# Head-mixing attention: the row maximum taken in two halves of 512 keys

## The edit

The logits' semaphore is raised once more, after the first 512 keys. VectorE waits for that and takes the maximum of the first bank, then waits for the second and takes its maximum into a new tile; the scaling takes the smaller of the two negated maxima and multiplies it by the scale.

```diff
             def row_max(n, slot):
+                dve.wait_ge(half_done, made(n))
+                nc.vector.tensor_reduce(top[:, slot:slot + 1], psL[:, slot % 2, 0:512], AX_X, ALU.max, negate=True).then_inc(top_done, 1)
                 dve.wait_ge(logits_done, made(n))
-                nc.vector.tensor_reduce(top[:, slot:slot + 1], psL[:, slot % 2, :], AX_X, ALU.max, negate=True).then_inc(top_done, 1)
+                nc.vector.tensor_reduce(top2[:, slot:slot + 1], psL[:, slot % 2, 512:1024], AX_X, ALU.max, negate=True).then_inc(top2_done, 1)
                 dve.wait_ge(top_done, made(n))
-                nc.vector.tensor_scalar(nmax[:, slot:slot + 1], top[:, slot:slot + 1], iscale[:, 0:1], None, ALU.mult).then_inc(max_done, 1)
+                dve.wait_ge(top2_done, made(n))
+                nc.vector.scalar_tensor_tensor(nmax[:, slot:slot + 1], top[:, slot:slot + 1], top2[:, slot:slot + 1], iscale[:, 0:1],
+                                               ALU.min, ALU.mult).then_inc(max_done, 1)
...
                         for left, right in ((q_hi, k_hi), (q_hi, k_lo), (q_lo, k_hi)):
                             last = nc.tensor.matmul(psL[:, slot % 2, keys], left[:, slot, c, :], right[:, c, keys], start=k == 0, stop=k == 5)
                             k += 1
-                last.then_inc(logits_done, 1)
+                    last.then_inc(logits_done if half else half_done, 1)
```

More of the change, by code:

```diff
@@ L446, in talking_heads @@
         top = sb("top", [P, SLOTS])
+        top2 = sb("top2", [P, SLOTS])
         nmax = sb("nmax", [P, SLOTS])
@@ L530, in talking_heads @@
         q_built = sem("q_built")
+        half_done = sem("half_done")
         logits_done = sem("logits_done")
         top_done = sem("top_done")
+        top2_done = sem("top2_done")
         max_done = sem("max_done")
@@ L623, in _ @@
         def _(dve):
-            for sem_ in (q_hi_done, top_done, max_done, sum_scaled, rsum_done, p_lo_done):
+            for sem_ in (q_hi_done, top_done, top2_done, max_done, sum_scaled, rsum_done, p_lo_done):
                 dve.sem_inc(sem_, SLOTS)
@@ L998, in _ @@
             pe.sem_inc(logits_done, SLOTS)
+            pe.sem_inc(half_done, SLOTS)
             pe.sem_inc(mixed_done, 2 * SLOTS)
```

## The program it belongs to

```python
logits = jnp.einsum('bhid,bhjd->bhij', q, k) * SCALE
logits = jnp.einsum('bhij,gh->bgij', logits, Wpre)
attn = jax.nn.softmax(logits, axis=-1)
attn = jnp.einsum('bhij,gh->bgij', attn, Wpost)
out = jnp.einsum('bhij,bhjd->bhid', attn, v)
```

## Where the time went without the edit

| What | Value |
|---|---|
| median of the three runs | 3672.54 us |
| profiled execution, its own time | 3668.97 us |
| span in the trace | 3667.2 us |
| TensorE busy | 3207.7 us (87%) |
| VectorE busy | 2436.3 us (66%) |
| ScalarE busy | 2072.6 us (57%) |
| from 1450 to 1780 us (330 us): TensorE, VectorE, ScalarE busy | 312.91, 245.36, 233.69 us |
| granted TensorE clock in that stretch | 1.00 |

### One profiled run, no edit

One profiled execution on the slowest core, in us unless ns is written; L12 is line 12 of the kernel. 1 busy time (PEld: TensorE's weight loads), 2 busy tenths in 40 slices (PEclk: granted clock), 3 DMA queues, 4 the chain that ended last, 5 costly groups with the idle time before them and its releaser, 6 DMA issues. The chain is left out here.

```text
span 3667.2 us, 108813 instructions
## 1 busy us (share of the span) xinstructions
PE 3207.7 (87%) x44036; PEld 1942.6 (53%) x44036; DVE 2436.3 (66%) x4795; ACT 2072.6 (57%) x3153; POOL 1104.4 (30%) x1378
## 2 busy tenths in 40 slices
PE   3795899999999999999999999999963987788978
PEld 1574555555655555655555565555532765444446
DVE  6412777777687777678778767777756218455567
ACT  2121577877588788578878757787841211344421
POOL 1522433333333333333333233332312434100015
PEclk7797999999999999999999999999985998899989
DMA  4333000000000000000000000000013332000001
GB/s 146 92 69 70 1 3 3 1 1 4 14 3 2 3 1 2 16 2 3 1 1 3 3 3 3 3 1 1 4 55 102 72 59 69 1 1 0 0 1 46
DMA packets 74527, 79.36 MB, mean 22 GB/s; under 512 B 14608, under 2 KB 69312, under 8 KB 74304
## 3 DMA queue, kind: packets, MB, share of 16 engines
q1 hardware_dynamic: 62080, 60.08, 5.2%
q0 software_dynamic: 12288, 17.05, 2.8%
HBM read 51.68 MB, written 29.62 MB: 22 GB/s over the span
## 5 line engine op out<-in xcount | busy, mean ns | idle before, releaser
L660 DVE TENSOR_REDUCE at_top<-at_logits 128x1 f32<-128x1024 f32 x512 | 627.1, 1225 | 438.4 <-PE at_logits L1046 438.2
L925 ACT ACTIVATE at_p_full<-at_logits,at_nmax,at_iscale 128x1024 f32<-128x1024 f32 x512 | 616.8, 1205 | 398.0 <-DVE at_nmax L662 397.8
L1046 PE MATMUL at_logits<-at_k_hi,at_q_hi 128*128 128x512 f16 x2048 | 780.9, 381 | 28.4 <-issue 15.3
L1046 PE MATMUL at_logits<-at_k_hi,at_q_lo 128*128 128x512 f16 x2048 | 776.2, 379 | 0.0
L1046 PE MATMUL at_logits<-at_k_lo,at_q_hi 128*128 128x512 f16 x2048 | 776.2, 379 | 0.0
L866 POOL TENSOR_TENSOR at_q_lo<-at_q_full,at_q_hi 128x256 f16<-128x256 f32 x512 | 343.7, 671 | 1230.5 <-DVE at_q_hi L655 1226.0
L674 DVE SCALAR_TENSOR_TENSOR at_p_lo<-at_p_full,at_rsum,at_p_hi 128x1024 f16<-128x1024 f32 x512 | 655.6, 1281 | 6.6 <-ACT at_p_hi L931 6.6
L931 ACT ACTIVATE at_p_hi<-at_p_full,at_rsum 128x1024 f16<-128x1024 f32 x512 | 596.9, 1166 | 10.1 <-DVE at_rsum L669 10.1
L935 ACT COPY at_a<-at_mixed 128x512 f32 (+1 forms) x1024 | 544.1, 585 | 14.1 <-PE at_mixed L1062 14.1
L1058 PEld LDWEIGHTS at_mixed<-at_wp_hi,at_p_hi 64*128 64x128 f16 x8192 | 358.0, 95 | 317.0 <-ACT at_a L935 263.0
L1058 PE MATMUL at_mixed<-at_wp_hi,at_p_hi 64*128 64x64 f16 x8192 | 418.3, 191 | 87.5 <-ACT at_a L935 82.8
(11 more groups left out here) (269 smaller groups left out, 4194.9 us busy)
## 6 DMA issues: line engine op xcount, KB each, us to landing
moe_x_wdown<-in_W_down SPq DMA_DIRECT2D x16, 640.0 KB
rows_scratch<-moe_r_rows SPq DMA_DIRECT2D x2, 4224.0 KB, 15.0
moe_x_wup<-in_W_up SPq DMA_DIRECT2D x8, 682.0 KB, 5.5
moe_r_x<-in_x SPq DMA_DIRECT2D x8, 512.0 KB, 8.9
at_x<-x_scratch SPq DMA_DIRECT2D x4, 1024.0 KB, 5.4
x_scratch<-at_x SPq DMA_DIRECT2D x32, 128.0 KB, 1.7
moe_r_x<-x_scratch SPq DMA_DIRECT2D x8, 512.0 KB, 8.8
last_x_residual<-x_scratch SPq DMA_DIRECT2D x8, 512.0 KB, 8.4
```

What stands on the lines that cost most here:

```text
L660: nc.vector.tensor_reduce(top[:, slot:slot + 1], psL[:, slot % 2, :], AX_X, ALU.max, negate=True).then_inc(top_done, 1)
L925: nc.scalar.activation(p_full[:, slot % 2, :], psL[:, slot % 2, :], ACT.Exp, bias=nmax[:, slot:slot + 1], scale=iscale[:, 0:1], accum_out= ...
L1046: last = nc.tensor.matmul(psL[:, slot % 2, keys], left[:, slot, c, :], right[:, c, keys], start=k == 0, stop=k == 5)
```

## Measured

Faster: a run takes 2.3% less time than it did.

The changed kernel took 3588.84 us (median; 3587.69 to 3589.68), against 3672.48 us for the kernel before in the same session: 83.6 us less, a ratio of 0.9772 with a 95% interval of [0.9755, 0.9789]. The profiled execution spans 3587.9 us. The granted TensorE clock from 1450 to 1780 us is 1.00 of full speed (2.4 GHz), as before.

What follows compares the result with a forecast made beforehand. The prediction took a cycle of two groups, with no engine full, as the bound: 7.51 us becomes about 6.97 us. The ideal gain of 138 us, counted at 70% as about 95 us, gave 3,578 us, between 3,540 and 3,635 us.

Steps and rivals of the forecast that it cites:

- a ring of two groups: Attention loop: maximum, exponential, copies, mixing, next logits, maximum again; two groups take 7.51 us, forecast to become about 6.97 us.
- The logits' wait closes the ring, and what leaves the maximum shortens it: VectorE waits 0.86 us per group for TensorE's logits; taking half the maximum out was to shorten the two-group cycle.
- A maximum over 512 columns takes 0.69 us: VectorE's half maximum, estimated from a 684 ns addition on 512 PSUM columns; the 1024-column maximum takes 1225 ns.
- where 0.15 was forecast: Price of the split on VectorE: 0.15 us more work per group, two maxima of 0.69 us against one of 1.23.
- The ring becomes 0.54 us shorter, 6.97 us: After the last logit 0.69 us stands instead of 1.23 us, so two groups take 6.97 instead of 7.51 us.
- VectorE becomes nearly full: VectorE's own work per group rises from 3.30 to 3.45 us, or 6.90 us for two groups, near the forecast 6.97.
- rings that are all nearly full disturb each other: Attention loop: one reason given for counting only 70% of the ideal 138 us gain; no separate size.
- In the attention loop no engine is full: Starting claim: engines wait on each other; VectorE waits 438.4 us in all for TensorE's logits before its row maxima.
- TensorE paces the groups beside `attend` and at a batch's start: Groups beside a tile's attend or a batch's start were to gain less than the ideal 0.27 us per group.
- 70% of an ideal 138 us, about 95 us: Whole attention loop: ideal gain 0.27 us in each of 512 groups, 138 us, of which 70% was counted.

## Review

### Why the prediction was right in the main, and where it missed

The main cause is a ring of two groups: row maximum and its scaling (VectorE), exponential and copies of the mixed matrix (ScalarE), mixing of the heads and next logits (TensorE), maximum again. The change took half of the maximum out of it, since the first half now runs while TensorE still makes the second half's logits. In a steady stretch the ring went from 7.51 to 7.05 us, and TensorE's idle time ahead of the mixing from 87.5 to 14.9 us in all. With the halves kept but the first also held until the last logit, the kernel took 3708.89 us, 120 us more than the 3588.84 us of the changed kernel and 36 us more than the kernel before. So the overlap is worth 120 us, the split costs 36 us, and the difference is the gain of 84 us.

Step by step:

- *The logits' wait closes the ring, and what leaves the maximum shortens it.* Right: without the overlap the gain was gone and the kernel 36 us slower than before.
- *A maximum over 512 columns takes 0.69 us.* Right: 690 ns. VectorE's two halves cost 79 us more in all than the one maximum (706.2 against 627.1 us), 0.154 us per group, where 0.15 was forecast.
- *The ring becomes 0.54 us shorter, 6.97 us.* Mis-sized: 0.46 us, 7.05 us. The scaling after the maxima waits for two semaphores instead of one and starts 0.11 us after the maximum's end instead of 0.04 us. With both maxima on one semaphore and one wait the gap was 0.04 us again and the kernel took 3571.44 us. The forecast had no term for the second wait; it is worth 17 us.
- *VectorE becomes nearly full, and rings that are all nearly full disturb each other.* Right that it is nearly full, wrong as a reason for a smaller gain. VectorE follows TensorE: with the first half's maximum taken over only 64 of its 512 keys it was freed of 0.47 us in each of 512 groups, and the kernel took 3583.45 us, 5 us less. In the tile read, nearly all of that lay in the five groups after `attend`, TensorE's products with the values.
- *In the attention loop no engine is full; TensorE paces the groups beside `attend` and at a batch's start.* Missed for the steady groups. TensorE was busy for 312.91 of 330 us before the change, and a group in which it waits for nothing takes it 3.50 us. Two such groups are 7.00 us, so the forecast ring of 6.97 us lay just below what TensorE needs. The changed kernel's 7.05 us had almost reached it.
- *70% of an ideal 138 us, about 95 us.* The ideal was half of 0.54 us in each of 512 groups; the measured 83.6 us are 61% of it. The share was a guess, and a tile of 16 groups shows what it stands for: two groups at `attend` gain nothing (the forecast had them gain less), five gain 0.55 us together, and nine gain 1.99 us, 0.22 us each, nearly half of the ring's 0.46 us.
- *3,578 us, from 3,540 to 3,635.* It came to 3588.84 us, 11 us above the forecast; 17 us went to the second wait. The mechanism was right, but so close a number owes something to luck: half of the reason given for the 70% did not hold.

The overlap has VectorE read one PSUM bank while TensorE writes another. The first half's maximum took 690 ns then, and 691 ns when it started after its group's last logit. In both cases TensorE was writing other banks for most of that time, so the two figures do not show what its writing costs a maximum. The Trainium skill says in PSUM — Partial Sum Buffer, PSUM bank collisions raise a hardware error, that two engines on different banks run clean.

The scaling reads the maxima that VectorE has just written, and waits for them. With one wait it started 0.04 us after the maximum's end, with two 0.11 us; no run leaves the wait out. The Trainium skill says in VectorE: DVE Perf Modes, The DRAIN you can't avoid, of eight copies with a semaphore after each, that "the semaphore costs nothing extra here". A second wait ahead of one instruction is another case: here it cost 0.07 us.

Left open: the ring's other parts (the exponential, the copies and TensorE's own 0.80 and 2.80 us) were not shortened one by one. That the ring passes through them is argued from the timeline, and with TensorE's own 7.00 us for two groups so near, a shorter exponential or copy should give little in steady groups; no run shows it. Why five groups of a tile gain only 0.11 us each is open too.

### What to carry to other kernels

Find the ring, add its steps start to start and check that they sum to the period. Then only what leaves the ring counts, and work that moves into a wait can be nearly free even on an engine that looks full. Ask next how far the ring can shrink before it meets the engine with the most work: here 7.51 us could shrink to 7.00. When one producer becomes two, let both raise one semaphore: here a second wait on the ring cost 17 us. Gains of a steady stretch have to be multiplied by the groups that are in it, not by all groups.

### What the runs showed of the hardware

- A second semaphore wait ahead of one VectorE instruction cost 0.07 us: 53.2 us of idle time over 512 scalings against 18.0 us with one wait.
- With the first half's maximum cut to 64 keys, at the end of a loop of four groups, TensorE started its first logits after 0.23 us that no releaser explains. The second halves' maxima there stood 3.69 us apart instead of 3.50 to 3.55, though VectorE had been freed.
- A group in which TensorE waited for nothing (12 logits products of 512 columns, then the 48 products of the mixing) took it 3.50 us at a granted clock of 1.00; in no trace did it take less than 3.49 us.
- VectorE's maximum over 64, 512 and 1024 columns of PSUM took 223, 690 and 1225 ns.
